# Opening and last blocks of an adaLN transformer block rebuilt, with the PSUM banks dealt out anew

### What is the reference?

```python
mod = (silu(c) @ wmod).reshape(N, 6, 1, D)             # N = 2, D = 512
sa, ca, ga, sb, cb, gb = (mod[:, i] for i in range(6))  # ga, gb: clamped to |.| >= 0.25
h = layernorm(x) * (1 + ca) + sa                        # x: (2, 1024, 512) f32
z = conv1d(h, conv_w, taps=3, 'SAME') + conv_b          # 512 -> 3*128, split into q, k, v
qh, kh, vh = z_q @ wq + bq, z_k @ wk + bk, z_v @ wv + bv  # 16 heads of 64
p = softmax(causal(qh @ kh.T / 8))                      # inside blocks of 128 tokens
x = x + ga * (((p @ vh) @ wo + bo) @ proj_w + proj_b)
h = layernorm(x) * (1 + cb) + sb
base = h @ base_w.T + base_b
combine = top-2 of softmax(h @ router_w.T), normalised  # 16 experts
delta = einsum(combine, h @ A.T, B)                     # rank 64 for each expert
x = x + gb * (base + 0.5 * delta)
```

### Which lines change?

- The opening: both first chunks of `x` are loaded before the modulation weights, the second and third parts of the convolution weights are issued after one transpose each, each piece of a split signals by itself, and the first chunk's convolution waits for the piece that it reads; part of it stands before `vb` in the list. `cols` becomes a transpose.
- The mask is added to the scores by four matmuls of 64 rows and 64 columns of weights in place of two of 128 by 128.
- PSUM: `W` has one bank and `F` two, taken in turn; the last chunk's two feed-forward sums take the scores' banks.
- The last two chunks' residual is loaded into the buffer of the first norm's input (`xa`) in place of `xb`, and the last chunk's `hs2`, `rw` and last addition move from GpSimd to VectorE; the last half's `G` and its split use the softmax's tiles.
- The stage list is in a new order throughout; its head and its end are shown.

```diff
-        na:0:0 sil:0:0 halo:0:0 nb:0:0 hs:0:0 na:1:0 row:0:0 cols:0:0 nb:1:0 hs:1:0 sp:0:0 halo:1:0 sp:0:2 vb:0:0
-        c:0:15 sp:0:1 c:0:9 vb:0:1 sp:0:3 c:0:15 sp:0:4 c:0:15 sp:0:5 c:0:6 qk:0:2 c:0:12 qk:0:0 na:2:0 qk:0:5
+        na:0:0 sil:0:0 halo:0:0 nb:0:0 na:1:0 hs:0:0 row:0:0 nb:1:0 hs:1:0 cols:0:0 sp:0:0 c:0:6 sp:0:1 sp:0:2 c:0:9
+        halo:1:0 c:0:18 vb:0:0 na:2:0 vb:0:1 sp:0:3 c:0:9 sp:0:4 c:0:24 nb:2:0 c:0:3 qk:0:0 c:0:3 qk:0:1 sp:0:6
...
-        fb:6:0 G:6:0 pv:7:2 pv:7:3 gh:6:0 wo:7:0 xr:7:0 pr:7:0 pr:7:1 G:6:1 l2a:7:0 gh:6:1 fl:6:0 fb:6:1 l2b:7:0
-        hs2:7:0 lr:7:0 gbb:7:0 ro:7:0 rw:7:0 G:7:0 fl:6:1 fb:7:0 gh:7:0 G:7:1 gh:7:1 fl:7:0 fb:7:1 fl:7:1
+        pv:7:2 lr:6:0 fb:6:0 ro:6:0 pv:7:3 rw:6:0 G:6:0 wo:7:0 pr:7:0 pr:7:1 l2a:7:0 gh:6:0 fl:5:1 l2b:7:0 fb:6:1
+        hs2:7:0 G:6:1 gh:6:1 fl:6:0 lr:7:0 ro:7:0 rw:7:0 fb:7:0 G:7:0 fb:7:1 G:7:1 gh:7:0 fl:6:1 gbb:7:0 gh:7:1
+        fl:7:0 fl:7:1
...
-        W, F = [psum(f"W{i}") for i in range(2)], psum("F")
+        W, F = [psum("W0")], [psum(f"F{i}") for i in range(2)]
...
+        xres = lambda j: xb[:, j % 2] if j < NCH - 2 else xa[:, j % 2]
+        LAST = 2 * NCH - 1
+        F_BANK = {LAST - 1: S[0][0], LAST: S[0][1]}
+        f_bank = lambda i: F_BANK.get(i, F[i % 2])
+        G_of = lambda i: G[:] if i < LAST else prob[:].rearrange("p h (a r) -> p (h a) r", r=R)
...
-            sp.dma_start(xa[:, 0], xin[0]).then_inc(ld_xa[0], 16)
+            for i in range(2):
+                sp.dma_start(xa[:, i], xin[i]).then_inc(ld_xa[i], 16)
             for c in range(DC):
                 sp.dma_start(wma[:, c, 0:2, :], wmod_v[:, c, 0:2, :]).then_inc(ld[f"wma{c}"], 16)
-            sp.dma_start(xa[:, 1], xin[1]).then_inc(ld_xa[1], 16)
             sp.dma_start(cw_raw[:, 0], cw_in[:, 0]).then_inc(ld["cw0"], 16)
...
-                    if j == 0:
-                        for i in range(1, 3):
-                            sp.dma_start(cw_raw[:, i], cw_in[:, i]).then_inc(ld[f"cw{i}"], 16)
+                    if j < 2:
+                        sp.dma_start(cw_raw[:, j + 1], cw_in[:, j + 1]).then_inc(ld[f"cw{j + 1}"], 16)
...
-                    elif 2 <= j < NCH - 2:
-                        sp.dma_start(xa[:, j % 2], xin[j + 2]).then_inc(ld_xa[j % 2], 16)
+                    elif j >= 2:
+                        sp.dma_start(xa[:, j % 2], xin[j + 2 if j < NCH - 2 else j]).then_inc(ld_xa[j % 2], 16)
...
-                        ins = nc.scalar.activation(dst, src, ACT.Copy, scale=scale)
-                    ins.then_inc(split_hi, 1)
+                        nc.scalar.activation(dst, src, ACT.Copy, scale=scale).then_inc(split_hi, 1)
...
+                elif s == "rw" and j == NCH - 1:
+                    dve.wait_ge(ex_ready, j + 1)
...
+                    dve.wait_ge(g_ready, 2 * j)
+                    nc.vector.tensor_tensor(cmb[:], oh[:, 0], oh[:, 1], ALU.add).then_inc(cmb_last, 1)
...
-                    nc.vector.tensor_tensor(ob[:, n], F[:], gbB[:, batch(j)], ALU.mult).then_inc(f_done, 1)
+                    nc.vector.tensor_tensor(ob[:, n], f_bank(i)[:], gbB[:, batch(j)], ALU.mult).then_inc(f_done, 1)
+                    if i == LAST:
+                        dve.wait_ge(f_done, i + 1)
+                        dve.wait_ge(pool_bias, i + 1)
+                        nc.vector.tensor_tensor(xres(j)[:, n], xres(j)[:, n], ob[:, n], ALU.add).then_inc(x_last, 1)
...
-                        if j == 0:
-                            pe.wait_ge(split_lo, split_by(i))
...
+                    if j == 0 and tap == 0 and (a, b) == (HI, HI):
+                        pe.wait_ge(split_lo, split_first(i) + c + 1)
...
                     for h in range(2):
-                        nc.tensor.matmul(S[i % len(S)][h][:], ident16[:], mask[:].rearrange("p h k -> p (h k)"), start=True, stop=False)
+                        for g in range(2):
+                            rows = slice(DH * (g ^ h), DH * (g ^ h) + DH)
+                            nc.tensor.matmul(S[i % len(S)][h][DH * g:DH * (g + 1), :].rearrange("p (q k) -> p q k", q=4),
+                                             ident16[rows, rows], mask[rows, h].unsqueeze(1).broadcast_to([DH, 4, P]),
+                                             start=True, stop=False)
...
-                    if 2 * j + n > 0:
-                        pe.wait_ge(f_done, 2 * j + n)
+                    use = 2 * j + n
+                    if use in F_BANK:
+                        pe.wait_ge(s_done, 4 * NCH)
+                    elif use > 1:
+                        pe.wait_ge(f_done, use - 1)
```

More of the change, by code:

```diff
@@ L70, in bass_adaln_block @@
[L70 to L79, removed]
@@ new lines, in bass_adaln_block @@
+        bias:0:0 c:1:3 e:0:1 c:1:3 nz:0:1 c:1:3 s:0:2 xr:0:0 pj:0:1 c:1:3 m:0:2 c:1:6 ph:0:1 na:4:0 c:1:3 sp:0:8
+        c:1:15 e:0:2 nz:0:2 c:1:3 cols:0:1 v:0:1 qk:1:0 pv:0:0 s:0:3 qk:1:5 m:0:3 ph:0:2 pick:0:2 qk:1:4 qk:1:1
+        pv:0:1 c:1:3 sp:0:10 c:1:9 e:0:3 c:1:6 nz:0:3 c:1:12 pick:0:3 c:1:3 qk:1:6 v:0:3 c:1:3 hs:3:0 s:1:0 m:1:0
+        halo:3:0 fbias:0:0 ph:0:3 qk:1:2 v:1:0 c:2:3 sp:0:7 c:2:6 e:1:0 c:2:3 nz:1:0 c:2:9 pick:0:4 pv:0:2 c:2:3
+        qk:1:3 c:2:12 qk:1:7 s:1:1 m:1:1 ph:1:0 pv:0:3 pick:0:5 v:1:1 c:2:9 sp:0:9 c:2:6 e:1:1 c:2:3 nz:1:1 c:2:6
@@ new lines, in bass_adaln_block @@
+        qk:2:1 wo:0:0 c:2:3 s:1:2 c:2:6 m:1:2 c:2:3 pr:0:1 ph:1:1 pr:0:0 v:1:2 l2a:0:0 qk:2:5 qk:2:0 c:2:3 e:1:2
+        c:2:6 nb:4:0 c:2:12 nz:1:2 c:2:3 l2b:0:0 c:2:9 pv:1:0 v:1:3 c:2:3 lb:0:0 s:1:3 hs2:0:0 hs:4:0 na:5:0 v:2:0
+        v:2:1 m:1:3 qk:2:4 qk:2:3 xr:1:0 ph:1:2 qk:2:6 pv:1:1 lb:0:1 qk:2:2 lr:0:0 c:3:12 halo:4:0 c:3:3 e:1:3 c:3:3
+        nz:1:3 c:3:6 s:2:0 ro:0:0 c:3:6 m:2:0 rw:0:0 ph:1:3 pv:1:2 qk:2:7 c:3:18 e:2:0 c:3:9 nb:5:0 c:3:6 nz:2:0
+        c:3:6 ra:0:0 c:3:3 v:2:2 v:2:3 s:2:1 m:2:1 qk:3:1 ph:2:0 c:3:6 G:0:0 pv:1:3 c:3:3 sp:0:11 e:2:1 nz:2:1 c:3:9
@@ new lines, in bass_adaln_block @@
+        ra:0:1 c:3:9 gbb:0:0 fb:0:0 gh:0:0 c:3:3 G:0:1 wo:1:0 c:3:3 s:2:2 m:2:2 ph:2:1 c:3:3 qk:3:5 pv:2:0 fb:0:1
+        pr:1:1 pr:1:0 e:2:2 nz:2:2 hs:5:0 l2a:1:0 v:3:1 qk:3:4 s:2:3 m:2:3 ph:2:2 qk:3:0 fl:0:0 halo:5:0 gh:0:1
+        e:2:3 l2b:1:0 nz:2:3 qk:3:7 qk:3:3 c:4:9 pv:2:1 hs2:1:0 c:4:3 s:3:0 c:4:6 m:3:0 gbb:1:0 c:4:9 ph:2:3 qk:3:2
+        pv:2:2 c:4:3 sp:0:12 c:4:6 fl:0:1 e:3:0 v:3:3 lr:1:0 nz:3:0 s:3:1 ra:0:2 ro:1:0 na:6:0 qk:3:6 ph:3:0 c:4:15
+        m:3:1 c:4:12 rw:1:0 qk:4:1 c:4:6 sp:0:13 c:4:3 fb:1:1 e:3:1 nz:3:1 pv:2:3 G:1:0 fb:1:0 v:3:2 v:3:0 s:3:2
@@ new lines, in bass_adaln_block @@
+        m:3:2 ph:3:1 qk:4:5 gh:1:0 c:4:9 qk:4:4 c:4:21 nb:6:0 c:4:3 e:3:2 G:1:1 c:4:3 nz:3:2 wo:2:0 qk:4:0 hs:6:0
+        s:3:3 m:3:3 v:4:3 pv:3:0 ph:3:2 gh:1:1 xr:2:0 qk:4:3 qk:4:6 fl:1:0 halo:6:0 pr:2:1 e:3:3 nz:3:3 na:7:0
+        qk:4:2 v:4:0 s:4:0 c:5:3 pv:3:1 c:5:6 m:4:0 c:5:6 ph:3:3 c:5:6 pr:2:0 c:5:3 pv:3:2 qk:4:7 e:4:0 c:5:3 nz:4:0
+        c:5:6 l2a:2:0 c:5:3 fl:1:1 s:4:1 m:4:1 ph:4:0 qk:5:1 pv:3:3 e:4:1 c:5:6 l2b:2:0 c:5:6 nz:4:1 c:5:6 hs2:2:0
+        nb:7:0 c:5:6 v:4:1 c:5:9 wo:3:0 c:5:3 s:4:2 m:4:2 ph:4:1 v:4:2 qk:5:5 pv:4:0 c:5:12 xr:3:0 c:5:9 ra:0:3
@@ new lines, in bass_adaln_block @@
+        c:5:3 e:4:2 c:5:3 nz:4:2 c:5:9 qk:5:0 qk:5:4 s:4:3 lr:2:0 hs:7:0 m:4:3 ph:4:2 v:5:2 pv:4:1 qk:5:6 qk:5:3
+        gbb:2:0 fb:2:1 pr:3:0 halo:7:0 c:6:3 e:4:3 c:6:12 nz:4:3 c:6:3 ro:2:0 c:6:3 s:5:0 c:6:3 m:5:0 rw:2:0 ph:4:3
+        c:6:9 qk:5:2 pr:3:1 G:2:0 c:6:3 l2a:3:0 pv:4:2 fb:2:0 e:5:0 v:5:0 c:6:3 qk:5:7 nz:5:0 c:6:3 gh:2:0 c:6:6
+        pv:4:3 c:6:6 s:5:1 m:5:1 G:2:1 ph:5:0 v:5:3 gh:2:1 c:6:6 e:5:1 c:6:9 l2b:3:0 nz:5:1 wo:4:0 hs2:3:0 fl:2:0
+        c:6:3 pv:5:0 s:5:2 ph:5:1 m:5:2 qk:6:4 qk:6:5 v:5:1 e:5:2 gbb:3:0 nz:5:2 fl:2:1 lr:3:0 c:6:9 s:5:3 ro:3:0
@@ new lines, in bass_adaln_block @@
+        c:6:3 m:5:3 c:6:6 rw:3:0 ph:5:2 c:6:6 qk:6:1 G:3:0 qk:6:0 c:6:3 xr:4:0 c:6:9 e:5:3 nz:5:3 fb:3:0 pv:5:1
+        gh:3:0 qk:6:2 qk:6:3 fb:3:1 pr:4:1 s:6:0 m:6:0 pr:4:0 ph:5:3 c:7:3 G:3:1 c:7:3 l2a:4:0 c:7:3 sp:0:14 ra:0:4
+        c:7:3 gh:3:1 pv:5:2 e:6:0 nz:6:0 l2b:4:0 qk:6:7 hs2:4:0 c:7:3 fl:3:0 s:6:1 m:6:1 ph:6:0 c:7:3 sp:0:15 qk:6:6
+        c:7:18 ra:0:5 e:6:1 fl:3:1 v:6:2 nz:6:1 pv:5:3 qk:7:1 s:6:2 v:6:0 m:6:2 v:6:1 ph:6:1 sp:0:16 qk:7:0 wo:5:0
+        v:6:3 e:6:2 gbb:4:0 c:7:9 xr:5:0 c:7:6 nz:6:2 c:7:9 pr:5:0 pv:6:0 c:7:3 s:6:3 m:6:3 c:7:9 pr:5:1 ph:6:2
@@ new lines, in bass_adaln_block @@
+        xr:6:0 l2a:5:0 pv:6:1 qk:7:4 qk:7:5 lr:4:0 e:6:3 nz:6:3 ro:4:0 fb:4:0 c:7:3 s:7:0 c:7:3 m:7:0 c:7:6 rw:4:0
+        G:4:0 ph:6:3 c:7:3 pv:6:2 c:7:3 qk:7:2 qk:7:3 c:7:6 l2b:5:0 e:7:0 c:7:12 fb:4:1 nz:7:0 gh:4:0 pv:6:3 s:7:1
+        m:7:1 hs2:5:0 qk:7:6 ph:7:0 qk:7:7 wo:6:0 v:7:3 G:4:1 v:7:0 e:7:1 pr:6:1 pr:6:0 xr:7:0 l2a:6:0 v:7:2 lr:5:0
+        gh:4:1 nz:7:1 s:7:2 ro:5:0 m:7:2 rw:5:0 ph:7:1 G:5:0 l2b:6:0 v:7:1 e:7:2 nz:7:2 fl:4:0 pv:7:0 gh:5:0 fl:4:1
+        s:7:3 G:5:1 fb:5:0 m:7:3 ph:7:2 fb:5:1 hs2:6:0 e:7:3 nz:7:3 gh:5:1 gbb:5:0 pv:7:1 gbb:6:0 ph:7:3 fl:5:0
@@ L311, in bass_adaln_block @@
```

(104 more changed lines are left out.)

55 lines of the change are left out of this document (18 added, 37 removed).

### What did one profiled run look like?

How to read it: one execution, slowest core, us unless ns; L and a number is a source line. 1 busy time by engine, 2 the same in 40 slices (tenths; PEclk the granted TensorE clock), 3 DMA queues, 4 the chain that set the end, 5 groups by cost and what they waited for, 6 DMA issues and landing times.

```text
span 488.2 us, 10987 instructions
## 1 busy us (share of the span) xinstructions
PE 430.4 (88%) x4082; PEld 277.1 (57%) x4114; DVE 349.9 (72%) x664; ACT 300.6 (62%) x974; POOL 264.8 (54%) x315
## 2 busy tenths in 40 slices
PE   4399998799989999999979999998999998975666
PEld 0175665576767576856657557655765654441322
DVE  4688989789969987998747756897589777334120
ACT  2554589777878697795557767636777764421110
POOL 3102613146476735988458457683468789618421
PEclk9799999899999999999998999998999999897899
DMA  8997864613765657548436694636346475532141
GB/s 319 281 381 309 230 160 85 122 37 63 142 167 126 130 111 174 130 56 152 106 81 126 119 157 119 88 96 136 88 87 121 105 161 118 105 87 74 34 109 43
DMA packets 144901, 65.09 MB, mean 133 GB/s; under 512 B 134704, under 2 KB 134960, under 8 KB 144464
## 3 DMA queue, kind: packets, MB, share of 16 engines
q1 hardware_dynamic: 144704, 64.37, 56.6%
q10 hardware_dynamic: 144, 0.02, 0.1%
HBM read 26.63 MB, written 4.19 MB: 63 GB/s over the span
## 4 chain that ended last, share of the span: by engine, by line
PE 50%; DVE 15%; issue 9%; DMA 8%; ACT 7%; POOL 7%; SPq 4%; POOLq 0%; ACTq 0%; DVEq 0%
PE F L961 15%; PE C L1071 12%; PE C L961 10%; PE W L1129 4%; PE S L1112 3%; ACT prob L671 3%; DMA xb<-in_x_dram 3%; DVE p L876 2%; DVE nm L870 2%; SPq L452 2%; DVE qk L856 2%; DVE xn L919 2%; DVE g L948 2%; POOL G L587 2%; POOL xb L550 2%
## 5 line engine op out<-in xcount | busy, mean ns | idle before, releaser
L1071 PE MATMUL C<-hT,cw 128*128 128x256 f16 x864 | 109.2, 278 | 2.2 <-DVE xb L897 2.2
L1071 PEld LDWEIGHTS C<-hT,cw 128*128 128x128 f16 x864 | 83.4, 99 | 24.9 <-issue 6.3
L671 ACT ACTIVATE prob<-S,nms 128x128 f32<-128x128 f32 x256 | 89.9, 378 | 7.8 <-DVE p L876 7.0
L555 POOL TENSOR_TENSOR prob<-prob,rinv 128x1024 f32<-128x1024 f32 x32 | 61.2, 1912 | 61.4 <-DVE rinv L881 61.3
L961 PE MATMUL F<-btw,gT 128*128 128x512 f16 x384 | 87.9, 387 | 5.2 <-DMA gT<-g 5.2
L961 PEld LDWEIGHTS F<-btw,gT 128*128 128x128 f16 x384 | 37.6, 100 | 51.1 <-DMA gT<-g 6.8
L642 ACT ACTIVATE qk<-C,bqk 128x256 f16<-128x256 f32 x128 | 52.2, 482 | 18.9 <-PE C L961 18.4
L856 DVE SCALAR_TENSOR_TENSOR qk<-C,bqk,qk 128x256 f16<-128x256 f32 x128 | 54.1, 472 | 4.8 <-ACT qk L642 4.7
L671 ACT ACTIVATION_READ_ACCUMULATOR prob<-S,nms 128x1 f32 x256 | 55.6, 217 | 0.0
L961 PE MATMUL C<-cv,pw 128*128 128x256 f16 x384 | 50.5, 276 | 3.7 <-DVE qk L856 2.0
L961 PE MATMUL F<-bsw,h 128*128 128x512 f16 x192 | 46.6, 395 | 5.7 <-DVE ob L955 5.7
(11 more groups left out here) (160 smaller groups left out, 699.0 us busy)
## 6 DMA issues: line engine op xcount, KB each, us to landing
xa<-in_x_dram SPq DMA_DIRECT2D x8, 512.0 KB, 5.0
xb<-in_x_dram SPq DMA_DIRECT2D x8, 512.0 KB, 4.4
out_dram<-xb SPq DMA_DIRECT2D x16, 256.0 KB, 2.0
wmb<-in_wmod_dram SPq DMA_DIRECT2D x1, 3072.0 KB, 19.4
cw_raw<-in_cw_dram SPq DMA_DIRECT2D x3, 768.0 KB, 6.3
raw<-in_cw_dram SPq DMA_DIRECT2D x3, 768.0 KB, 5.2
wma<-in_wmod_dram SPq DMA_DIRECT2D x4, 512.0 KB, 6.2
bt_raw<-in_btw_dram SPq DMA_DIRECT2D x2, 1024.0 KB, 9.5
```

The source lines that it names most:

```text
L555: nc.gpsimd.tensor_tensor(prob[:], prob[:], rinv[:, i % 2].unsqueeze(2).broadcast_to([P, 8, P]), ALU.mult).then_inc(p_normal, 1)
L671: ins = nc.scalar.activation(prob[:, h], S[i % len(S)][h // 4][:, (h % 4) * P:(h % 4 + 1) * P], ACT.Exp, bias=nms[:, i % 2, h:h + 1], scal ...
L1071: ins = nc.tensor.matmul(bank_c[:, 0:CH], cw[:, i, a, c, tap, :], hT[:, j % 2, b, c, OWN - 1 + tap:OWN - 1 + tap + CH], start=step == 0, s ...
```

### How long did it take before?

| | before |
|---|---|
| median of 3 runs | 492.44 us (490.63 to 493.06) |
| the profiled execution: time, span | 490.08 us, 488.2 us |
| TensorE matmuls busy | 430.4 us (88%) |
| VectorE, ScalarE, GpSimd busy | 349.9, 300.6, 264.8 us |
| mean granted TensorE clock | 0.968 of 2.4 GHz |
| TensorE busy, 0 to 14 us, 14 to 37 us | 5.33 us, 16.09 us |
| TensorE busy, 400 to 440, 440 to 460, 460 to 488 us | 33.66, 11.47, 17.98 us |
| ScalarE eviction of V's product, mean of 32 | 605 ns |
| 128x256 convolution matmul, mean | 278 ns |

### What was expected?

TensorE was taken to bound the middle (busy 430.4 of 488.2 us); gains in its idle time and own work, 4 + 4 + 4 + 4 + 1 - 3 = 14 us, gave 478.5 us, range 470 to 487.

### What happened to the run time?

Faster: a run takes 4.3% less time than it did.

The changed kernel takes 471.42 us (median of 4 runs, 470.41 to 472.08). Before, in the same session, it was 492.75 us; the ratio is 0.9566, 95% interval 0.9522 to 0.9610, so 21.3 us were gained. The profiled execution took 470.41 us, with a span of 468.4 us.

The account below looks back on a forecast made before the run.

Parts of the forecast that it names:

- The opening: Start: 33 convolution matmuls, needing only the first third of the weights, stand in the 6.3 us load; about 4 us back.
- The masks: Mask matmuls, two per unit become four quarter-size ones that can overlap: 0.2 us from each of 32 units, 4 us counted.
- The residual: Last blocks: loaded from the other buffer, the residual comes much earlier for the bias add and projection; about 4 us.
- The last base products: End: with banks of its own, the last half's base product fills TensorE's 3.84 us hole before the delta products; 4 us.
- The single bank for V's product: One bank makes 32 products and 8 projections wait for each ACT and DVE eviction; 3 us charged against the gain.
- The danger named in the prediction: Single bank: two thirds of 40 uses wait about 0.8 us, 21 us lost, time 497 us; slower given 0.07.
- The VectorE share of the last chunk: Last chunk: routing weights and the last add on VectorE (DVE) give about 1 us.

### Why was the prediction right, and what it missed?

The forecast was 478.5 us with a range of 470 to 487 us; 471.4 us was measured. The direction and the range held, but the gain was 21.3 us where 14 us were forecast. That the range held is in part luck: two of its terms came out short, and the largest part of the gain was not in the sum.

**The main cause, not priced: the order of the stages from chunk 5 on.** The forecast priced parts of the change one by one and left the new list as a whole out of the sum. With all of the new code and the old list the kernel took 497.0 us, 0.9% more than before. With the new list from chunk 5's convolution on it took 478.4 us, with the new list only up to that point 492.2 us, with all of it 471.4 us. So 18.6 us of the 25.6 us that the list is worth on the new code come from its late half alone; the early half mostly wins back what the code's new order of loads loses under the old list. In the late half the convolution and attention of chunks 5 to 7 run ahead of the feed-forward products of chunks 2 to 5: the last convolution matmul starts at 368.6 us in place of 395.2 us, and eight delta products in place of six stand behind it. The products left behind fill TensorE while the last chunk goes through its projection, norm, router and transposes. TensorE's idle time behind 400 us is 13.6 us in place of 25.1 us. With the old late half it is 21.3 us (a span of 488.3 us less 400 us and 67.0 us busy), in spite of all the new banks and buffers. Holding the same products back only behind the last convolution did not do it (493.5 us): without work moved ahead, TensorE was idle for 13.2 us between 325 and 400 us, against 4.1 us before.

**The clock is a part of it.** Behind 400 us the granted clock was 0.92 before and 0.98 after. Three rows of TensorE's timeline before, then the window of the first (the granted clock is the third number from the end):

```profile
444.54 5.28 PE L961 MATMUL F<-bsw,h 128*128 128x512 f16 x12 [4.00 <-DVE ob L955]
454.36 1.76 PE L961 MATMUL C<-arw,h 128*128 128x80 f16 x24 [4.53 <-issue]
455.91 6.04 PE L961 MATMUL F<-btw,gT 128*128 128x512 f16 x24
```

```profile
444.50:449.80 5.30, 5.26 (x12) 1.61 (x12) 1.92 (x2) 1.15 (x2) 4.28 (x5) 0.50 0.57 148
```

Behind a hole of 4.0 us the 12 matmuls of a base product ran at 0.50, 1.2 GHz, and took 5.28 us, against 2.75 us at the full clock. The last router product took 1.76 us against 1.02 us after, and the delta product behind it 6.04 us against 5.34 us: with the base product, 4.0 us that the low clock cost in this stretch. So a filled hole gave back more than its own length, which the forecast did not count. The Trainium skill, TensorE: Matmul & The Clock Gate, in its part on the HAM clock gate, says that the clock is at half when TensorE has been idle and at full when it is busy; the trace agrees in these rows. Not every hole had this price: behind one of 3.84 us, at 469.4 us, the clock stayed at 1.00.

**The opening: 4 us forecast, no gain.** The step was that 33 convolution matmuls stand in the 6.3 us wait for the other two thirds of the weights, and that TensorE carries the time on. They do stand ahead of V's bias sums, but they hardly fill the wait: TensorE idles 4.7 us until 19.7 us for VectorE's split of the first third, where it had idled 6.1 us until 20.9 us for the loads. The last convolution matmul of the first chunk is only 0.9 us earlier. Then, at 60.4 us, TensorE waits 6.9 us for VectorE to empty a bank, and in the first 100 us it is idle for 21.9 us, 20.5 us before. With the new code and the new list only up to chunk 5 the kernel took as long as before (ratio 0.9998). The step that failed is the filling of the wait: the load of the first third was issued at 3.9 us, but its split began only at 18.3 us, when VectorE had done the columns of the modulation, and behind it VectorE was the limit again.

**The masks: 4 us forecast, 3 to 4 us measured.** With the old masks in the changed kernel it took 475.7 us, 4.3 us more by the medians and 3.2 us by the ratios, the two intervals overlapping. The mechanism holds in the trace: the first score starts 0.35 us behind the first of four small mask matmuls and 0.52 us behind the first of two large ones, 0.17 us in each of 32 units where 0.2 us was taken.

**The residual: 4 us forecast, 5.5 us measured alone.** In the kernel before, with only this moved, the time was 488.2 us beside 493.7 us (3.0 to 7.8 us by the interval). The forecast had the projection wait for the load and the bias add; its matmuls ran at 433.9 us, and what waited was their eviction on VectorE, 4.6 us, and behind it the eviction of the feed-forward sums, for which TensorE stood 4.0 us. What the forecast missed is the buffer's second use, which is read from the code: it lets the bias add and the projection of chunk 6 stand ahead of the additions of chunk 4.

**The last base products: 4 us forecast, 2 to 3 us.** With them put back between the delta products the kernel took 473.4 us, a difference that the intervals do not quite clear of zero. The forecast let them fill a hole of 3.84 us in full; 2.36 us of hole remain even with them ahead.

**The single bank for V's product: 3 us charged.** Its charge depends on the list: TensorE's products with V wait 1.4 us for that bank's eviction under the new list and 6.7 us under the old one, none before. The danger named in the prediction was 21 us lost through this bank and a time of 497 us. The new code with the old list did take 497.0 us, but by chance: of that time this bank's waits are 6.7 us. The VectorE share of the last chunk (1 us forecast) was not measured alone.

The terms do not add up to the result, since they were priced for an order that the change does not keep. Which single moves of the late half matter most stays open.

### What carries over to other kernels?

When a change brings new buffers together with a new order, price the order: ask which stages the buffers allow to move, and what will then be left to fill the longest dependent chain at the end. Run the new code once with the old order; here that one run showed that the code alone gained nothing. In this kernel, work held back helped the end only when other work on the same engine was moved ahead in its place; otherwise its hole opened earlier.

### What did the runs show of the hardware?

Four mask matmuls with 64 rows and 64 columns of weights, each in its own quarter of TensorE and each streaming 512 columns, appear in the trace as one piece of 0.41 us, as long as a single one (400 ns, the median). Two of 128 by 128 take 0.59 us together. The Trainium skill, TensorEngine Tiling (Array Packing), in its overview, gives four independent tiles for 64 by 64; the trace agrees with these numbers.

The clock fell behind most of the long holes near the end, and the price was paid by the products behind them. With the new code and the old late half of the list, 24 delta matmuls took 8.06 us behind a hole of 4.3 us, and 5.34 us without one. The hole's length alone does not tell it in these runs: behind one of 3.84 us in the kernel before, 24 delta matmuls took 5.35 us at a clock of 1.00, and behind one of 3.28 us, with the residual's buffer alone moved, they took 6.81 us.
